# Output product of an attention-and-experts kernel: three split passes behind the down tiles instead of one fp32 pass later, with own buffers for the last batch's result

## The diff under test

- `Wo` is split into a high and a low part once (its raw form lands in the free half of `xv`), and `att` too in each batch. The two halves of `att` are written over hidden tile 0's parts, whose three down passes must be done (new semaphore `first_down`).
- The output product becomes three fp32r matmuls right behind down tile 4, in section 8; in section 9 the two score units are followed by the weighted sum alone.
- VectorE makes `att` and its two parts ahead of the low parts of projections 2 and 3 (in the last two batches ScalarE makes the high part). In the tail the numerator and `att` of the last batch are placed one step earlier, the result of the batch before one step later, and that batch's output product comes behind the last up tile of the last batch.
- The last batch's residual and result use the two halves of `sil`. Its residual is loaded ahead of its reciprocal's round trip through memory, once the experts of the batches before have no more use for `sil`.

```diff
         w_hi, w_lo = sb("w_hi", [P, WCOLS], fp32r), sb("w_lo", [P, WCOLS], fp32r)
-        wv_s, wo_s = sb("wv", [P, H * DV]), sb("wo", [P, D])
+        wv_s = sb("wv", [P, H * DV])
+        wo_hi, wo_lo = sb("wo_hi", [P, D], fp32r), sb("wo_lo", [P, D], fp32r)
         wd_hi, wd_lo = sb("wd_hi", [P, TILES, D], fp32r), sb("wd_lo", [P, TILES, D], fp32r)
...
         wd_in, wd_hi_ready, wd_lo_ready = (sem(n) for n in ("wd_in", "wd_hi_ready", "wd_lo_ready"))
+        wo_hi_ready, wo_lo_ready, att_hi_ready, att_lo_ready = (sem(n) for n in (
+            "wo_hi_ready", "wo_lo_ready", "att_hi_ready", "att_lo_ready"))
+        first_down = sem("first_down")
         hid_hi_ready, hid_lo_ready, y_turned, late_chosen_in = (sem(n) for n in (
...
             "last_den_in", "last_num_in", "last_recip_out", "last_rec_in"))
+        last_xres_in = sem("last_xres_in")
+
+        def att_of(b):
+            return last_att if very_last(b) else att[:]
+
+        def att_hi_of(b):
+            return hi_of(b, 0)
+
+        def att_lo_of(b):
+            return lo_of(b, 0)
+
+        def y_of(b):
+            return sil[:, 0, :] if very_last(b) else y[:]
+
+        def xres_of(b):
+            return sil[:, 1, :] if very_last(b) else xres[:]
...
                     sp.dma_start(xv[:, 0:D], w_down[:, TILES - 1]).then_inc(wd_in, 16)
-                    sp.dma_start(wo_s[:], w_o).then_inc(late_in, 16)
+                    sp.dma_start(xv[:, D:2 * D], w_o).then_inc(late_in, 16)
                 if experts:
...
                 if isinstance(i, int) and i == NB:
+                    residual(NB - 1)
                     reciprocal_round(NB - 1)
...
                 if isinstance(i, int) and i == NB:
-                    residual(NB - 1)
                     result_out(NB - 1, PIECES // 2)
...
             def residual(f):
-                if not isinstance(f, int) or f > 0:
+                if very_last(f):
+                    sp.wait_ge(hid_lo_ready, LAST[0] * TILES)
+                elif not isinstance(f, int) or f > 0:
                     sp.wait_ge(y_ready, f)
...
                 for c in range(PIECES):
-                    sp.dma_start(rows_of_piece(xres, c), piece_of(x, f, c)).then_inc(xres_in, 16)
+                    sp.dma_start(rows_of_piece(xres_of(f), c), piece_of(x, f, c)).then_inc(
+                        last_xres_in if very_last(f) else xres_in, 16)
...
                 for c in range(pieces):
-                    sp.dma_start(piece_of(out, f, c), rows_of_piece(y, c)).then_inc(y_out, 16)
+                    sp.dma_start(piece_of(out, f, c), rows_of_piece(y_of(f), c)).then_inc(y_out, 16)
...
                 nc.scalar.activation(selT[:].rearrange("p q n -> p (q n)"), ps_x[2][:], ACT.Copy).then_inc(selT_ready, 1)
+
+            def attended_hi(b):
+
+                act.wait_ge(att_ready, b + 1)
+                act.wait_ge(first_down, b + 1)
+                nc.scalar.activation(att_hi_of(b), att_of(b), ACT.Copy).then_inc(att_hi_ready, 1)
...
                 silu(b, 1)
+                attended_hi(a)
                 hidden_hi(b, 0)
...
                 silu(b, 4)
+                attended_hi(b)
                 hidden_hi(b, 3)
...
                 for c in range(PIECES // 2, PIECES):
-                    nc.scalar.dma_start(piece_of(out, NB - 1, c), rows_of_piece(y, c)).then_inc(y_out, 16)
+                    nc.scalar.dma_start(piece_of(out, NB - 1, c), rows_of_piece(y_of(NB - 1), c)).then_inc(y_out, 16)
...
                                         ALU.subtract).then_inc(wd_lo_ready, 1)
+                dve.wait_ge(late_in, 16)
+                nc.vector.tensor_scalar(wo_hi[:], xv[:, D:2 * D], 1.0, None, ALU.mult).then_inc(wo_hi_ready, 1)
+                dve.wait_ge(wo_hi_ready, 1)
+                nc.vector.tensor_tensor(wo_lo[:], xv[:, D:2 * D], wo_hi[:].bitcast(fp32),
+                                        ALU.subtract).then_inc(wo_lo_ready, 1)
                 dve.wait_ge(wd_lo_ready, 1)
+                dve.wait_ge(wo_lo_ready, 1)
...
-                dve.wait_ge(late_in, 16)
                 dve.wait_ge(wd_in, 16 * 2)
...
                 numerator(f)
+                attended(f)
+                att_parts(f)
                 if project:
...
                     qk_lo(n, 3)
-                attended(f)
-                if project:
                     copy_xv(n)
...
                     dve.wait_ge(out_ps, f)
-                to, by = (last_att, last_rec) if very_last(f) else (att[:], rec[:])
-                nc.vector.tensor_tensor(to, cum_of(f), by, ALU.mult).then_inc(att_ready, 1)
+                by = last_rec if very_last(f) else rec[:]
+                nc.vector.tensor_tensor(att_of(f), cum_of(f), by, ALU.mult).then_inc(att_ready, 1)
+
+            def att_parts(f):
+
+                dve.wait_ge(first_down, f + 1)
+                if not is_last(f):
+                    dve.wait_ge(att_ready, f + 1)
+                    nc.vector.tensor_scalar(att_hi_of(f), att_of(f), 1.0, None, ALU.mult).then_inc(att_hi_ready, 1)
+                dve.wait_ge(att_hi_ready, f + 1)
+                nc.vector.tensor_tensor(att_lo_of(f), att_of(f), att_hi_of(f).bitcast(fp32),
+                                        ALU.subtract).then_inc(att_lo_ready, 1)
...
                 dve.wait_ge(out_ps, f + 1)
-                if not isinstance(f, int) or f > 0:
+                if not (isinstance(f, int) and f in (0, NB - 1)):
                     dve.wait_ge(y_out, f * (16 * PIECES))
-                nc.vector.transpose(y[:], out_bank(f)).then_inc(y_turned, 1)
-                dve.wait_ge(xres_in, f * (16 * PIECES) + 16 * PIECES)
+                nc.vector.transpose(y_of(f), out_bank(f)).then_inc(y_turned, 1)
+                if very_last(f):
+                    dve.wait_ge(last_xres_in, 16 * PIECES)
+                else:
+                    dve.wait_ge(xres_in, f * (16 * PIECES) + 16 * PIECES)
                 dve.wait_ge(y_turned, f + 1)
-                nc.vector.tensor_tensor(y[:], y[:], xres[:], ALU.add).then_inc(y_ready, 1)
+                nc.vector.tensor_tensor(y_of(f), y_of(f), xres_of(f), ALU.add).then_inc(y_ready, 1)
...
                 product(b, 1)
+                att_parts(a)
                 parts(b, 0)
+                numerator(b)
+                parts(b, 1)
                 product(b, 2)
-                parts(b, 1)
-                numerator(b)
+                attended(b)
                 product(b, 3)
                 parts(b, 2)
-                attended(b)
                 product(b, 4)
                 parts(b, 3)
+                att_parts(b)
+                parts(b, 4)
                 result(a)
-                parts(b, 4)
                 result(b)
...
                 for n, (w, h) in enumerate(((wd_hi, hi_of(b, j)), (wd_lo, hi_of(b, j)), (wd_hi, lo_of(b, j)))):
-                    nc.tensor.matmul(out_bank(b), w[:, j, :], h, start=(j == 0 and n == 0), stop=False,
-                                     skip_group_check=True)
+                    last = nc.tensor.matmul(out_bank(b), w[:, j, :], h, start=(j == 0 and n == 0), stop=False,
+                                            skip_group_check=True)
+                if j == 0:
+                    last.then_inc(first_down, 1)
...
             def attention_out(b):
-                pe.wait_ge(att_ready, b + 1)
-                nc.tensor.matmul(out_bank(b), wo_s[:], last_att if very_last(b) else att[:], start=False, stop=True,
-                                 skip_group_check=True).then_inc(out_ps, 1)
+
+                pe.wait_ge(att_lo_ready, b + 1)
+                if isinstance(b, int) and b == 0:
+                    pe.wait_ge(wo_lo_ready, 1)
+                for n, (w, h) in enumerate(((wo_hi, att_hi_of(b)), (wo_lo, att_hi_of(b)), (wo_hi, att_lo_of(b)))):
+                    last = nc.tensor.matmul(out_bank(b), w[:], h, start=False, stop=(n == 2 and not very_last(b)),
+                                            skip_group_check=True)
+                if not very_last(b):
+                    last.then_inc(out_ps, 1)
...
                         downs(4)
+                        attention_out(f)
                     elif k == 9:
-                        attention_out(f)
                         if attend:
...
                 down(a, TILES - 1)
-                attention_out(a)
                 pe.wait_ge(silu_ready, a * TILES + 5)
...
                 up(b, 4)
+                attention_out(a)
                 pe.wait_ge(hid_ready, b * TILES + 2)
...
                     down(b, j)
-                pe.wait_ge(att_ready, b + 1)
-                nc.tensor.matmul(out_bank(b), wo_s[:], last_att, start=False, stop=False, skip_group_check=True)
+                attention_out(b)
                 pe.wait_ge(hid_lo_ready, b * TILES + TILES)
```

## The program it belongs to

```
# x: 16 batches x 512 tokens x 128; xn = layernorm(x)
q, k, v = xn @ Wq, xn @ Wk, xn @ Wv          # 16 heads, 16 features for q and k, 8 for v
fq, fk  = [1, q/2, (q outer q)/(4*sqrt 2)], the same of k      # feature map
w       = tril(fq @ fk.T)                    # a square per score
att     = (w @ v) / (rowsum(w) + 1e-9)       # heads back to 128 columns
experts = sum over 8 experts of sel_e * mean_weight_e * down_e(silu(xn @ gate_e) * (xn @ up_e)) + shared expert
out     = x + att @ Wo + experts             # att @ Wo is the product that is changed
```

## The kernel as it stood

| | |
|---|---|
| time, median of 3 runs | 601.61 us (600.69 to 601.96) |
| profiled execution, own time | 601.06 us, span 599.3 us |
| granted TensorE clock, mean | 0.986 |
| busy: TensorE | 568.7 us, 95% |
| busy: VectorE | 412.6 us, 69% |
| busy: ScalarE | 452.3 us, 75% |
| busy: GpSimd | 261.1 us, 44% |

### Its profile

One profiled execution on the slowest core, in us unless ns is written; L12 is line 12 of the kernel. 1 busy time (PEld: TensorE's weight loads), 2 busy tenths in 40 slices (PEclk: granted clock), 3 DMA queues, 4 the chain that ended last, 5 costly groups with the idle time before them and its releaser, 6 DMA issues.

```text
span 599.3 us, 14164 instructions
## 1 busy us (share of the span) xinstructions
PE 568.7 (95%) x4334; PEld 337.0 (56%) x4334; DVE 412.6 (69%) x768; ACT 452.3 (75%) x591; POOL 261.1 (44%) x483
## 2 busy tenths in 40 slices
PE   9868989799999999999999999999999999999992
PEld 4424545455565666555565656555566656655571
DVE  7976887858576756749575756748575756748484
ACT  6669998678787887878787887878787878878440
POOL 1323594244453544444443544445444544536340
PEclk9879999999999999999999999999999999999997
DMA  3962136646364565646363655646364645646233
GB/s 117 339 211 107 30 132 182 178 124 137 123 169 134 163 173 161 178 126 169 104 167 122 177 154 162 177 134 179 102 158 119 179 146 164 175 143 128 58 77 54
DMA packets 119591, 87.35 MB, mean 146 GB/s; under 512 B 77776, under 2 KB 88400, under 8 KB 118992
## 3 DMA queue, kind: packets, MB, share of 16 engines
q1 hardware_dynamic: 118512, 86.93, 51.4%
q10 hardware_dynamic: 1056, 0.13, 0.1%
HBM read 27.14 MB, written 9.57 MB: 61 GB/s over the span
## 4 chain that ended last, share of the span: by engine, by line
PE 77%; DVE 7%; ACT 6%; issue 6%; DMA 1%; SPq 1%; POOL 0%; ACTq 0%; DVEq 0%; POOLq 0%
PE ps_av L1258 24%; PE ps_s L1230 15%; PE ps_x L1278 9%; PE ps_x L1210 9%; PE ps_x L1212 6%; PE ps_x L1211 6%; ACT wts L531 3%; PE ps_x L1283 3%; PE ps_x L1297 2%; PE ps_av L1175 2%; ACT sil L550 1%; DMA xnT<-in_x 1%; DVE hid_lo L869 1%; ACT raw_sums L538 1%; ACT xnT L498 1%
## 5 line engine op out<-in xcount | busy, mean ns | idle before, releaser
L531 ACT ACTIVATE wts<-ps_s 128x1024 f32<-128x1024 f32 x320 | 312.2, 1028 | 42.8 <-PE ps_s L1230 40.8
L436 POOL TENSOR_SCALAR_AFFINE_SELECT wts<-wts 128x256 f32<-128x256 f32 x256 | 131.2, 536 | 140.2 <-ACT wts L531 138.6
L1258 PE MATMUL ps_av<-wts,v_padded 128*10 128x512 f32 (+3 forms) x2048 | 151.5, 437 | 0.9 <-ACT raw_sums L538 0.8
L1230 PE MATMUL ps_s<-q_stack,k_stack 64*128 64x512 f32 (+3 forms) x1024 | 124.6, 349 | 5.9 <-ACT wts L531 3.7
L1230 PEld LDWEIGHTS ps_s<-q_stack,k_stack 64*128 64x128 f32 x1024 | 79.2, 186 | 73.8 <-issue 45.0
L432 POOL TENSOR_SCALAR_AFFINE_SELECT wts<-wts 128x256 f32<-128x256 f32 x128 | 60.7, 475 | 129.9 <-ACT wts L531 127.6
L1258 PEld LDWEIGHTS ps_av<-wts,v_padded 128*10 128x10 f32 x2048 | 50.7, 92 | 87.6 <-issue 80.9
L538 ACT ACTIVATE raw_sums<-ps_av 128x512 f32<-128x512 f32 x64 | 38.3, 598 | 54.1 <-PE ps_av L1258 53.8
L846 DVE TENSOR_TENSOR sil<-sil,chosen 128x512 f32<-128x512 f32 x56 | 43.6, 778 | 46.8 <-ACT sil L550 45.6
L1210 PE MATMUL ps_x<-xa_hi,w_hi 128*128 128x512 f32 x157 | 69.2, 441 | 1.4 <-DVE sil L859 0.9
L429 POOL TENSOR_SCALAR_AFFINE_SELECT wts<-wts 128x512 f32<-128x512 f32 x64 | 47.3, 739 | 34.6 <-ACT wts L531 32.2
(11 more groups left out here) (190 smaller groups left out, 702.2 us busy)
## 6 DMA issues: line engine op xcount, KB each, us to landing
q_stack<-qk_parts SPq DMA_DIRECT2D x96, 256.0 KB, 2.8
k_stack<-qk_parts SPq DMA_DIRECT2D x96, 256.0 KB, 2.8
chosen<-choices SPq DMA_DIRECT2D x30, 256.0 KB, 4.1
sums<-raw_sums SPq DMA_DIRECT2D x64, 72.0 KB
xres<-in_x SPq DMA_DIRECT2D x64, 64.0 KB, 2.8
out<-y SPq DMA_DIRECT2D x62, 64.0 KB, 1.9
num<-sums SPq DMA_DIRECT2D x15, 256.0 KB, 3.4
rec<-recip SPq DMA_DIRECT2D x15, 256.0 KB, 3.6
```

The source lines that it names most:

```text
L436: nc.gpsimd.affine_select(out=v, in_=v, pattern=[[0, 2], [1, P]], **keep).then_inc(masked, 1)
L531: nc.scalar.activation(wts[:, g % 2, j, :], ps_s[:, u % 2, :], ACT.Square, bias=1.0, scale=0.25).then_inc(squares_ready, 1)
L1230: last = nc.tensor.matmul(ps_s[:, u % 2, a * S + lo:a * S + lo + S - key * P], k_st[rows, 2 * g + k, key * P:(key + 1) * P], q_st[rows, 2 ...
L1258: last = nc.tensor.matmul(ps_av[32 * j:32 * j + VCOLS, key * P:S], vp[:, key, g * GROUP + j, :], w, start=(n == 0), stop=(n == 3))
```

## Measured

Change in run time: -1.3%.

| | before | changed |
|---|---|---|
| time, median | 601.79 us (600.69 to 605.15, 4 runs) | 594.62 us (593.13 to 595.98, 4 runs) |
| ratio, 95% interval | | 0.9873, 0.9843 to 0.9902 |
| profiled execution, own time and span | 601.06, 599.3 us | 595.80, 594.1 us |
| busy: TensorE, VectorE | 568.7, 412.6 us | 565.8, 432.8 us |
| idle of TensorE ahead of the output product (page) | 0.0 us | 0.0 us |

The account below looks back on a forecast made before the run. The prediction took TensorE as the limit in the loop, busy 35.55 of 35.70 us. From 601.6 us it subtracted 5.0 for the loop and 3.2 for the tail: 593.4 us, range 591.2 to 597.0.

Parts of the forecast that it names:

- The loop's term: Loop: output product 1.06 us becomes three passes of about 0.70; 0.36 us less in each of 14 batches, 5.0 us.
- the number of switches stays: Loop, TensorE queue: the number of switches between score units and other work was to stay the same.
- VectorE's room: Loop: about 1.1 us more VectorE work per iteration, 12 us spare, counted as nothing; operand ready some 2 us early.
- The rival in which TensorE waits for the operand in every iteration: Loop: operand late, TensorE waits 0.6 us 14 times, tail gives nothing: 605 us; chance of slower 0.03.
- The tail: End of program: last add moves from 594.61 to about 591.4, a gain of 3.2 us, uncertain by 2.
- the other result's vector work: Tail: 1.4 us of VectorE work now standing in front of the last result, giving back part of the gain.
- The two waits: Tail, before the last add: 3.03 us for stores and 1.63 us for the residual; own buffers remove both.
- The early load of the residual: Tail: holds the queue 2.04 us ahead of the last reciprocal's round trip; last attention result about 2 us later.

## Review

### Why the prediction was right, and where its steps were off

The forecast was 593.4 us, from 5.0 us in the loop and 3.2 us in the tail; measured were 594.62 us, and 593.98 in a second set of runs of the same code. The forecast gain was 8.2 us; the medians, each beside the kernel before in the same set, give 7.2 and 8.5. The main cause of the gain is the loop: TensorE is busy 35.55 of 35.70 us there, and the output product became shorter on it by 0.36 us in each of 14 iterations. From the first down tile of batch 0 to that of batch 14 the kernel before takes 454.68 us, the changed one 449.71 in both of its traces: 4.97 us. That stretch hardly varies from trace to trace: it was 454.70 us in a second kernel with the old loop, and 449.81 and 449.91 in two more with the new one.

**The loop's term: right to 0.1 us.** It was read from start to start, 1.06 us for the fp32 product against three times 0.23 for down passes. The runs split it. With the three passes left at the old place the loop took 452.37 us, so they give 2.31 us; with the fp32 product moved behind the down tiles and nothing else it took 451.87 us, so the place gives 2.81 us; the two make 5.12 where both together measured 4.97. More than half of the gain is the place, which has nothing to do with precision: the product no longer stands between score units, which work on 64 rows, and the weighted sum, whose matmuls are of 128 rows and 10 columns. Next to such a seam, where the shape of the matmuls changes, they start 0.33 to 0.34 us apart instead of 0.23. The prediction said that the number of switches stays; that sentence was wrong, one switch fell away. Its sum was right all the same, because 1.06 us was read at the old place with the seams in it and 0.70 among down tiles without them.

The Trainium skill, TensorEngine Tiling (Array Packing), Key Properties, says that changing the tiling mode drains TensorE. The 0.1 us at each seam agrees, and so does that the first of the down passes behind an idle stop, with no change of shape, also starts 0.33 us ahead of the next (583.70 to 584.03 below); that draining is the cause is argued, not tested. The Trainium skill, FP8 and Floating Point Precision, TensorE Precision Notes, has true fp32 as four passes through the array. At the same place behind the down tiles, each up to the score unit that follows, the fp32 product takes 0.95 us (354.56 to 355.51 in the kernel with it moved) and the three split passes 0.79 (356.92 to 357.71). A fourth split pass would make about 1.02 us, an estimate from these rows, so the trace agrees roughly, and the profile shows two matmul records for the fp32 product.

**VectorE's room: right.** It got 1.1 us more to do in each iteration and waited 1.18 us in the middle for the first down tile, and the operand was still ready 2.4 us before its use; TensorE's idle time ahead of the product is 0.0. The prediction called the stretch of 35.70 us an iteration. An iteration is 32.5 us (454.68 / 14); the busy share that it drew from the stretch is unaffected. The rival in which TensorE waits for the operand in every iteration never came into play.

**The tail: direction right, 3.2 us forecast, 2.4 measured, and the size near it partly by luck.** The forecast was that own buffers remove the waits for the other result's stores and for the residual, 3.03 and 1.63 us, and that 1.5 us of these 4.66 come back through a later attention result and the other result's vector work. The waits do go: with the changed kernel put back to the shared buffers both waits returned as 3.67 and 1.47 us, and the stretch from batch 14's first down tile to the last add was 23.49 us, against 19.64 and 19.76 with them and 22.07 before the change. Four steps in sizing it failed:

- The two waits could not be gained whole. In the kernel before, TensorE's last pass ended only at 590.25, 1.0 us into the wait of 3.03 us:

```profile
589.86 0.39 PE L1576 MATMUL ps_s<-xa_lo,wd_hi 128*128 128x512 f32 x1
```

  With 0.82 us from the last transpose to the last add (588.67 to 589.49 in the changed kernel), the last add could have started at 591.1 instead of 594.61: 3.5 us at most, an estimate from these rows.
- The early load of the residual was to make the last attention result 2 us later and so give a part back. It cost nothing: with the load moved behind the reciprocal's round trip the stretch was 19.78 us. In the changed kernel the broadcast of the reciprocal, issued at 577.70, needs about 3.3 us and has landed at 581.0, and the last attention result starts at 581.77, the moment VectorE is through with the operation before it:

```profile
577.70 0.53 SPq L392 DMA_DIRECT2D raw_sums<-last_recip  x1
...
581.17 0.68 DVE L890 TENSOR_TENSOR wts<-ps_s,wts 128x512 f32<-128x512 f32 x1
...
581.77 0.68 DVE L1151 TENSOR_TENSOR raw_sums<-xv,raw_sums 128x512 f32<-128x512 f32 x1
```

  I had looked at when the operand comes and not at when the engine is free for it. The other result's vector work, counted with 1.4 us, cost nothing either: it ran from 585.97 to 587.47, ahead of VectorE's wait for TensorE.
- TensorE at the end was left out. In the changed kernel it sets the end of the tail: the last transpose waits 1.20 us for it. Its last pass ends 18.8 us after the first down tile of batch 14, in the kernel before 17.7; these 1.1 us turn the 3.5 us of the first step into the 2.4 measured. The windows view of 4 us of that stretch gives the granted clock as 0.57, so most of it ran at 1.2 GHz:

```profile
584.00:588.00 4.00, 3.77 (x10) 2.67 (x9) 3.37 (x6) 0.66 (x2) 0.00 (x0) 0.57 0.00 0
```

  Its timeline has the same passes at both levels:

```profile
583.70 0.50 PE L1329 MATMUL ps_s<-qk_parts,wd_hi 128*128 128x512 f32 x1 [1.42 <-DVE qk_parts L900]
584.03 0.39 PE L1329 MATMUL ps_s<-qk_parts,wd_lo 128*128 128x512 f32 x1
584.26 0.40 PE L1329 MATMUL ps_s<-qk_parts,wd_hi 128*128 128x512 f32 x1
...
586.35 0.63 PE L1340 MATMUL ps_s<-qk_parts,wo_hi 128*128 128x512 f32 x1
586.77 0.63 PE L1340 MATMUL ps_s<-qk_parts,wo_lo 128*128 128x512 f32 x1
```

  0.42 us from start to start instead of 0.23. The six distances from 584.90 (a first pass behind a short idle) to 587.62 take 2.7 us, where 0.33 and five times 0.23 make 1.5; VectorE could have used 1.20 us at most. With that back the tail would be about 18.4 us, an estimate from these rows, and the gain 3.6. Before the fall TensorE had stood 1.42 us for a hidden part. The clock was 0.60 at that place in the second trace too (582.5 to 586 us); in the kernel before it stayed 1.00 from 582 to 590 us. No run of the changed kernel held the clock up there, so that it costs about 1.2 us is argued from the rows and not shown by an experiment.
- VectorE's slowing beside GpSimd was left out too. Two of its operations in the changed kernel's tail took 1.67 and 1.66 us instead of 0.68 (rows in the last section), 2.0 us more; in the kernel before one took 1.32, 0.64 us more. From 576.20 to 587.47 VectorE has no wait in its rows, so this comes ahead of the hidden part that TensorE waited 1.42 us for. The same two took 1.65 to 1.66 us in two further traces. How much of the tail it costs was not tried.

So the 1.5 us that the forecast had given back stood on two steps that cost nothing, while TensorE, which it had left out, took 2.2 of the 4.66 us.

**The start: not in the forecast, and not the change's.** In the first pair of traces the changed kernel reached its first down tile 2.28 us later than the kernel before. The same code reached it 1.78 us earlier in a second trace, at 118.36 us, and the kernels that share the code of the kernel before up to there were at 116.72, 117.86 and 121.09 us. Of the difference between the two traces of the changed kernel 1.5 us lie in one weighted sum, 3.86 us at a granted clock of 0.57 and 2.34 us at 1.00. The start goes with the granted clock. Its mean over the first 116 us was 0.94 in the two latest starts (120.14 us in the changed kernel, 121.09 with the own buffers alone put into the kernel before), 0.97 in the earliest (116.72), and 0.96 in the five others, which lie at 117.72 to 118.66 us: one with the code of the kernel before (117.86), four with that of the changed one. So whether splitting `Wo` on VectorE costs some tenths can't be told from this spread, but 2.3 us it does not cost. Spreads of this size, 2.9 us among the first four runs of the changed kernel, are the reason to read the loop's gain between marks of the timeline and not from whole times.

### What to carry to other kernels

Read the cost of a matmul with its seams, from the start of what stands before to the start of what comes behind; where a queue is full, moving a product next to others of its shape can be worth as much as making it cheaper. Before charging a later operand, look at when the engine that takes it is free. When the waits of a tail are removed, the next one is close behind: here TensorE, whose last pass ended 1.0 us into the removed wait and then came 1.1 us later still, at the lower clock. So before counting a wait as gain, look at what else ends inside it.

### What the runs showed of the hardware

VectorE was slowed beside GpSimd where it reads two operands from SBUF. In the changed kernel's tail, timeline:

```profile
577.03 3.06 POOL L507 TENSOR_TENSOR wts<-wts,xnT 128x512 f32<-128x512 f32 x2 [0.87 <-ACT wts L573]
...
577.40 1.67 DVE L900 TENSOR_TENSOR qk_parts<-wts,qk_parts 128x512 fp32r<-128x512 f32 x1
...
578.99 1.66 DVE L1142 TENSOR_TENSOR xv<-raw_sums,xv 128x512 f32<-128x512 f32 x1
```

Both VectorE operations take 0.68 us elsewhere in this tail (580.57 and 573.67), and such a GpSimd operation takes 1.17 us in the kernel before, two 3.06 here. With the own buffers alone put into the kernel before, `att`, with both operands in SBUF, took 1.59 us beside such an operation, and 0.69 without them. In the kernel before, the product with one operand in PSUM took 0.68 us at 577.60 beside a GpSimd operation of 1.18 us that had begun at 577.53. The Trainium skill, SBUF — State Buffer, Who interferes with whom, says that a VectorE instruction with two SBUF inputs contends with a GpSimd instruction that reads SBUF; these rows agree. It was not tried what the tail would be without it.
